# The ema similarity as a column of the key bank, weights issued after the first x tile, ema work behind the first moments

### Which function is being tuned?

```python
# x: (4, 4096, 1024); layer norm without weights ahead of each part
def attn(x):                       # x = layernorm(x)
    out = gelu(x)
    n = out / norm(out)
    ema_sim = n @ (ema / norm(ema))
    sim = n @ n.T                  # 4096 x 4096 for each sequence
    seq_sim = max over earlier tokens of sim   # token 0: ema_sim
    familiarity = w_seq * seq_sim + (1 - w_seq) * ema_sim
    gate = 1 - alpha + alpha * exp(-tau * familiarity)
    return out * gate
def ffn(x):                        # x = layernorm(x)
    g = softmax(x @ gate_w.T)      # 8 experts, rank 16
    t = einsum('nh,erh->ner', x, lora_U)
    return x @ weight.T + einsum('ne,eor,ner->no', g, lora_V, t) / 16
x = x + attn(layernorm(x))
x = x + ffn(layernorm(x))
```

### Which lines change?

`kT` gets two columns in front, which hold the normalised ema vector twice. For the 12 slots with m % 4 != 3 the first similarity step starts at column 0, so that the ema similarity is column 0 of its PSUM bank; all later own-key steps of these slots are shifted by two, and the last is two columns wider. The bank is free again only after `ema_column` has read it. Slots 3, 7, 11 and 15 keep the one-column matmuls. On GpSimd the weight DMAs are issued ahead of the first variance (`vPb` just behind it), the first of them once the first x tile has landed. On VectorE the ema and scalar work comes behind the first moments. The lists of all five engines are put in a new order, with other splits of the normalise and copy work between VectorE and ScalarE.

```diff
-NORM = "DDDDDAAAAAADDADAAAADAADDDADAAADA"
+NORM = "DDDDDDAAAAADAAAADDDADDDADAAADDAD"
...
+def with_ema(m):
+    return m % 4 != 3
...
-    kT = sb("kT", [128, NCHUNK, T], BF16)
+    kT = sb("kT", [128, NCHUNK, 2 + T], BF16)
...
+    def key_columns(m, i, s):
+        w = step_width(m, i)
+        if s == 0 and with_ema(m):
+            return 512 * i, w + (2 if i == NSTEP[m] - 1 else 0)
+        return 2 + 2048 * s + 512 * i, w
+    ema_unit = {2 * QF[m]: m for m in range(NP) if with_ema(m)}
...
# GpSimd
-        def weights():
+        def gate_weights():
             e.dma_start(ugb[:, :, :], ugd.rearrange("(c q) o -> q c o", q=128)).then_inc(d_ug, 16)
+        def base_weights():
+            e.wait_ge(d_xm[0], 16)
             e.dma_start(wTb[:, :, :], wtd.rearrange("(c q) o -> q c o", q=128)).then_inc(d_w, 16)
+        def lora_weights():
             e.dma_start(vPb[:, :], vpd).then_inc(d_vp, 16)
...
-        constants(); var1(0, 0); ema_norm(); rstd1(0, 0); shift1(0, 0); weights(); var1(0, 1)
-        floor1(0, 0); rstd1(0, 1); var1(1, 0); inverse1(0, 0); shift1(0, 1); rstd1(1, 0); var1(1, 1)
+        base_weights(); gate_weights(); var1(0, 0); lora_weights(); rstd1(0, 0); var1(0, 1)
+        shift1(0, 0); rstd1(0, 1); constants(); var1(1, 0); ema_norm(); shift1(0, 1); rstd1(1, 0)
...
# TensorE, similarity(m, i, s)
-            with_ema = s == 0 and i == min(1, NSTEP[m] - 1)
-            if with_ema and m >= 1:
-                e.wait_ge(q_ecol, m)
+            ema_alone = s == 0 and i == min(1, NSTEP[m] - 1) and not with_ema(m)
+            if ema_alone and m >= 4:
+                e.wait_ge(q_ecol, m - 3)
             if n >= 3:
                 e.wait_ge(q_red, n - 2)
+            if n - 3 in ema_unit:
+                e.wait_ge(q_ecol, ema_unit[n - 3] + 1)
+            query = 2 + 128 * m
             for c in range(NCHUNK):
-                mm = e.matmul(psq[:, n % 3, 0:w], kT[:, c, 128 * m:128 * m + 128],
-                              kT[:, c, 2048 * s + 512 * i:2048 * s + 512 * i + w], start=(c == 0),
-                              stop=(c == NCHUNK - 1 and not last), skip_group_check=True)
-                if with_ema:
-                    em = e.matmul(psm[:, 0:1], kT[:, c, 128 * m:128 * m + 128], emaf[:, c:c + 1],
+                mm = e.matmul(psq[:, n % 3, 0:w], kT[:, c, query:query + 128], kT[:, c, col:col + w],
+                              start=(c == 0), stop=(c == NCHUNK - 1 and not last), skip_group_check=True)
+                if ema_alone:
+                    em = e.matmul(psm[:, 0:1], kT[:, c, query:query + 128], kT[:, c, 0:1],
                                   start=(c == 0), stop=(c == NCHUNK - 1), skip_group_check=True)
...
# VectorE
-        stats(0, 0); ema_square(); moments(0, 0); ema_sum(); scalars(); stats(0, 1); ema_keys()
-        moments(0, 1); stats(1, 0); moments(1, 0); stats(1, 1); moments(1, 1); normalise(0, 0)
+        stats(0, 0); moments(0, 0); stats(0, 1); moments(0, 1); ema_square(); stats(1, 0); ema_sum()
+        moments(1, 0); stats(1, 1); scalars(); ema_keys(); moments(1, 1); stats(2, 0); normalise(0, 0)
...
```

More of the change, by code:

```diff
@@ L353, in pool_program @@
[L353 to L368, removed]
@@ new lines, in pool_program @@
+        rstd1(2, 1); shift1(2, 1); floor1(1, 1); inverse1(1, 1); var(3); floor1(2, 0); rstd(3)
+        inverse1(2, 0); shift(3); floor1(2, 1); inverse1(2, 1); gate_exp(0); var(4); rstd(4); floor(3)
+        shift(4); inverse(3); gate_exp(1); h_var(0); h_rstd(0); h_shift(0); gate_exp(2); floor(4)
+        inverse(4); var(5); rstd(5); h_var(1); shift(5); h_rstd(1); h_shift(1); gate_exp(3)
+        softmax_exp(0); h_var(2); h_rstd(2); h_shift(2); floor(5); inverse(5); var(6); rstd(6); shift(6)
+        softmax_exp(1); h_var(3); h_rstd(3); h_shift(3); gate_exp(4); floor(6); inverse(6); var(7)
@@ new lines, in pool_program @@
+        rstd(7); shift(7); softmax_exp(2); h_var(4); gate_exp(5); h_rstd(4); floor(7); h_shift(4)
+        inverse(7); var(8); rstd(8); shift(8); softmax_exp(3); h_var(5); h_rstd(5); gate_exp(6)
+        h_shift(5); floor(8); var(9); inverse(8); rstd(9); shift(9); softmax_exp(4); var(10); rstd(10)
+        floor(9); shift(10); inverse(9); gate_exp(7); h_var(6); h_rstd(6); floor(10); h_shift(6)
+        inverse(10); var(11); rstd(11); shift(11); softmax_exp(5); floor(11); inverse(11); var(12)
+        h_var(7); rstd(12); h_rstd(7); shift(12); h_shift(7); gate_exp(8); softmax_exp(6); floor(12)
@@ new lines, in pool_program @@
+        var(13); inverse(12); rstd(13); shift(13); h_var(8); h_rstd(8); h_shift(8); gate_exp(9); var(14)
+        rstd(14); floor(13); shift(14); inverse(13); softmax_exp(7); var(15); rstd(15); shift(15)
+        h_var(9); h_rstd(9); h_shift(9); gate_exp(10); floor(14); inverse(14); h_var(10); h_rstd(10)
+        softmax_exp(8); h_shift(10); lines(); gate_exp(11); floor(15); inverse(15); softmax_exp(9)
+        h_var(11); h_rstd(11); h_shift(11); gate_exp(12); softmax_exp(10); h_var(12); h_rstd(12)
@@ L373, in pe_program @@
+        h_shift(12); gate_exp(13); h_var(13); h_rstd(13); h_shift(13); softmax_exp(11); gate_exp(14)
+        softmax_exp(12); h_var(14); h_rstd(14); h_shift(14); softmax_exp(13); softmax_exp(14)
+        h_rstd(15); h_shift(15)
     def pe_program(e):
@@ L499, in lora_half @@
                      start=False, stop=True, skip_group_check=True).then_inc(t_out, 1)
-        ema_square_sum(); key_transposes(0, 0); similarity(0, 0, 0); key_transposes(0, 1)
+        ema_square_sum(); key_transposes(0, 0); key_transposes(0, 1); similarity(0, 0, 0)
         similarity(0, 0, 1); key_transposes(1, 0); key_transposes(1, 1); similarity(1, 0, 0)
-        similarity(1, 0, 1); key_transposes(2, 0); key_transposes(2, 1); similarity(2, 0, 0)
+        key_transposes(2, 0); similarity(1, 0, 1); key_transposes(2, 1); similarity(2, 0, 0)
@@ L504, in pe_program @@
         similarity(2, 0, 1); key_transposes(3, 0); key_transposes(3, 1); similarity(3, 0, 0)
[L505 to L527, removed]
@@ L540, in pe_program @@
-        z_transposes(14); similarity(15, 3, 1); lora_gate(14); base(13); lora_out(13); base(14)
-        gated_transpose(14); z_half(0); z_half(1); lora_out(14); lora_gate(15); base_half(0)
-        base_half(1); gated_transpose(15); lora_half(0); lora_half(1)
+        z_transposes(0); similarity(3, 0, 1); key_transposes(4, 0); lora_gate(0); base(0)
+        key_transposes(4, 1); similarity(4, 0, 0); z_transposes(1); similarity(4, 0, 1)
+        gated_transpose(0); similarity(4, 1, 0); similarity(4, 1, 1); z_transposes(2); lora_out(0)
@@ new lines, in pe_program @@
+        lora_gate(1); key_transposes(5, 0); base(1); key_transposes(5, 1); gated_transpose(1)
+        similarity(5, 0, 0); lora_out(1); lora_gate(2); similarity(5, 0, 1); key_transposes(6, 0)
+        similarity(5, 1, 0); similarity(5, 1, 1); base(2); key_transposes(6, 1); gated_transpose(2)
+        similarity(6, 0, 0); lora_out(2); z_transposes(3); similarity(6, 0, 1); similarity(6, 1, 0)
+        key_transposes(7, 0); lora_gate(3); similarity(6, 1, 1); key_transposes(7, 1); base(3)
+        z_transposes(4); similarity(7, 0, 0); gated_transpose(3); similarity(7, 0, 1); lora_out(3)
@@ new lines, in pe_program @@
+        z_transposes(5); lora_gate(4); similarity(7, 1, 0); key_transposes(8, 0); similarity(7, 1, 1)
+        similarity(8, 0, 0); key_transposes(8, 1); base(4); gated_transpose(4); similarity(8, 0, 1)
+        key_transposes(9, 0); lora_out(4); lora_gate(5); similarity(8, 1, 0); key_transposes(9, 1)
+        similarity(8, 1, 1); key_transposes(10, 0); similarity(8, 2, 0); base(5); key_transposes(10, 1)
+        gated_transpose(5); similarity(8, 2, 1); similarity(9, 0, 0); lora_out(5); z_transposes(6)
@@ new lines, in pe_program @@
+        similarity(9, 0, 1); key_transposes(11, 0); lora_gate(6); similarity(9, 1, 0)
+        key_transposes(11, 1); similarity(9, 1, 1); similarity(9, 2, 0); z_transposes(7)
+        similarity(9, 2, 1); similarity(10, 0, 0); base(6); key_transposes(12, 0); gated_transpose(6)
+        similarity(10, 0, 1); key_transposes(12, 1); lora_out(6); lora_gate(7); similarity(10, 1, 0)
+        z_transposes(8); similarity(10, 1, 1); key_transposes(13, 0); similarity(10, 2, 0)
+        similarity(10, 2, 1); base(7); key_transposes(13, 1); similarity(11, 0, 0); gated_transpose(7)
@@ new lines, in pe_program @@
+        similarity(11, 0, 1); lora_out(7); z_transposes(9); similarity(11, 1, 0); lora_gate(8)
+        similarity(11, 1, 1); similarity(11, 2, 0); key_transposes(14, 0); similarity(11, 2, 1)
+        similarity(12, 0, 0); key_transposes(14, 1); gated_transpose(8); similarity(12, 0, 1)
+        similarity(12, 1, 0); lora_gate(9); z_transposes(10); similarity(12, 1, 1); similarity(12, 2, 0)
+        similarity(12, 2, 1); base(8); gated_transpose(9); similarity(12, 3, 0); lora_out(8)
+        similarity(12, 3, 1); similarity(13, 0, 0); similarity(13, 0, 1); key_transposes(15, 0)
@@ new lines, in pe_program @@
```

(148 more changed lines are left out.)

101 lines of the change are left out of this document (17 added, 84 removed).

### What does the profiler show before the change?

The page is one execution under the profiler, slowest core; times in us unless marked ns, Lnnn a source line. Parts: engine busy times, 40 slices in busy tenths (PEclk is TensorE's granted clock), DMA queues, the critical chain, the costliest instruction groups (busy, mean ns, idle before and its releaser), DMA issues.

```text
span 259.0 us, 5514 instructions; the slowest of 8 cores (255.5 to 259.0 us)
## 1 busy us (share of the span) xinstructions
PE 222.9 (86%) x1618; PEld 127.0 (49%) x1618; DVE 194.6 (75%) x454; ACT 142.1 (55%) x181; POOL 106.1 (41%) x205
## 2 busy tenths in 40 slices
PE   0002478799999999999999999999999999999993
PEld 0002365456575655555655555555564545544441
DVE  0487888999899989999999975967747554484742
ACT  2049898897799899794953529497130110001030
POOL 0396745555756545545273631434122402201400
PEclk9999997999999999999999999999999999999999
DMA  4799999400535712912602020202000101120033
GB/s 113 258 343 178 232 251 244 107 4 38 208 108 221 246 79 84 329 80 82 245 1 84 1 84 0 85 0 84 0 3 0 81 30 54 81 84 0 0 121 127
DMA packets 10174, 28.27 MB, mean 109 GB/s; under 512 B 2720, under 2 KB 2720, under 8 KB 10144
## 3 DMA queue, kind: packets, MB, share of 16 engines
q1 hardware_dynamic: 7632, 25.27, 27.2%
q0 software_dynamic: 2224, 2.64, 7.2%
q10 hardware_dynamic: 288, 0.01, 0.1%
HBM read 22.16 MB, written 8.39 MB: 118 GB/s over the span
## 4 chain that ended last, share of the span: by engine, by line
PE 81%; issue 6%; DMA 3%; DVE 3%; POOL 3%; ACT 1%; DVEq 1%; ACTq 0%; POOLq 0%
PE psq L417 45%; PE psb L459 19%; PE ptr L392 5%; DMA emacb<-emac 3%; PE psf L442 3%; PE ptr L399 2%; PE psb L473 2%; PE psb L493 1%; PE psq L459 1%; PE psq L426 1%; DVE kT L595 1%; DVE st L579 1%; DVE st L578 0%; POOL inv L270 0%; POOL ugb L246 0%
## 5 line engine op out<-in xcount | busy, mean ns | idle before, releaser
L417 PE MATMUL psq<-kT 128*128 128x512 bf16 (+3 forms) x640 | 133.4, 353 | 3.1 <-ACT kT L836 1.8
L417 PEld LDWEIGHTS psq<-kT 128*128 128x128 bf16 x640 | 60.4, 100 | 55.7 <-issue 4.9
L606 DVE TENSOR_REDUCE cmax<-psq 128x1 f32<-128x512 f32 (+3 forms) x80 | 48.2, 604 | 25.7 <-PE psq L417 17.4
L459 PE MATMUL psb<-wTb,z2T 128*128 128x512 bf16 x224 | 50.6, 379 | 0.0
L320 POOL TENSOR_TENSOR lexp<-cE,lsub 128x8 f32<-128x8 f32 x15 | 25.4, 1696 | 51.4 <-DVE lsub L667 51.2
L392 PE MATMUL ptr<-identb,ktok 128*128 128x128 bf16 x256 | 21.4, 232 | 16.9 <-DVE ktok L589 11.0
L459 PEld LDWEIGHTS psb<-wTb,z2T 128*128 128x128 bf16 x224 | 21.4, 98 | 23.5
L815 ACT ACTIVATE gm<-xm,nb,rs 128x1024 f32<-128x1024 f32 x15 | 18.5, 1236 | 22.8 <-DMA y<-gm 10.6
L392 PEld LDWEIGHTS ptr<-identb,ktok 128*128 128x128 bf16 x256 | 17.6, 104 | 21.5 <-issue 18.0
L855 ACT ACTIVATE tgTb<-psf 128x128 bf16<-128x128 f32 x16 | 4.4, 274 | 40.7 <-PE psf L464 40.7
L848 ACT ACTIVATE z2tok<-gm,hnb,hrs 128x1024 bf16<-128x1024 f32 x15 | 18.5, 1234 | 10.9 <-POOL hnb L313 10.9
(11 more groups left out here) (119 smaller groups left out, 314.5 us busy)
## 6 DMA issues: line engine op xcount, KB each, us to landing
xm<-x SPq DMA_DIRECT2D x16, 512.0 KB, 7.5
xo<-x SPq DMA_DIRECT2D x16, 512.0 KB, 8.2
y<-gm SPq DMA_DIRECT2D x15, 512.0 KB, 2.7
wTb<-wt POOLq DMA_DIRECT2D x1, 2048.0 KB, 34.0
y<-gm SPq DMA_DIRECT2D x2, 256.0 KB, 2.1
ugb<-ug POOLq DMA_DIRECT2D x1, 272.0 KB, 13.0
vPb<-vp POOLq DMA_DIRECT2D x1, 256.0 KB, 34.5
identb<-ident SPq DMA_DIRECT2D x1, 32.0 KB, 9.6
```

The lines of the kernel that those rows point to most:

```text
L417: mm = e.matmul(psq[:, n % 3, 0:w], kT[:, c, 128 * m:128 * m + 128], kT[:, c, 2048 * s + 512 * i:2048 * s + 512 * i + w], start=(c == 0), ...
L459: e.matmul(ps[:, o, :], z2T[:, m % 2, c, :], wTb[:, c, 512 * o:512 * o + 512], start=(c == 0), stop=False, skip_group_check=True)
L606: e.reduce_max(cmax[:, m, 2 * i + s:2 * i + s + 1], psq[:, n % 3, 0:w], axis=AX.X).then_inc(q_red, 1)
```

### How long did it take before?

| what | before |
|---|---|
| median of 3 runs | 260.77 us |
| profiled execution, its span on the slowest core | 260.52 us, 259.0 us |
| busy share PE, DVE, ACT, POOL | 86%, 75%, 55%, 41% |
| chain that ended last, PE's share | 81% |
| PE busy of the 10 us 40 to 50, 50 to 60 | 8.54 us, 9.71 us |
| PE busy of the 50 us 100 to 150, 150 to 200 and the 40 us 200 to 240 | 50.00, 50.00, 40.00 us |
| first base matmul (L459) starts | 53.01 us |
| one-column ema matmuls (L421) | 128, 173 ns each |
| issue of the weight DMAs on POOL: ugb, wTb, vPb | at 13.54, 14.66, 15.55 us; 1.12, 0.90, 0.56 us |
| issue to landing: ugb, wTb, vPb | 13.0, 34.0, 34.5 us |

### Faster or slower?

Change in run time: +2.0%.

The changed kernel takes 266.01 us (median of 4 runs, 264.01 to 267.2) against 260.69 us before: ratio 1.0196, 95% interval 1.0126 to 1.0265. It is slower, by 1.3 to 2.7%. The profiled execution took 265.74 us, its slowest core 264.1 us.

What follows compares the result with a forecast made beforehand. TensorE sets the end; before its work is continuous it waits for keys, bounded by ScalarE's gelu and square passes. 260.8 - 3.0 (front) - 1.8 (one-column matmuls) = 256.0 us, range 252.0 to 259.3.

Steps and rivals of the forecast that it cites:

- Where the time is set: Whole kernel: the end is when TensorE's work becomes continuous plus the work left; its chain of waits is 81% TensorE.
- The first gelu: Front, ScalarE: without VectorE's 2.37 us ema wait, it should start near 10.8 us, 2.6 us earlier than 13.40.
- the second: Front, second gelu: idle 2.99 us behind a shift after three weight issues; moving it puts ScalarE's stream about 4 us earlier.
- I count 3.0 us of it as kept: Front: of about 4 us gained by ScalarE's stream, 3.0 us shortens the kernel, as DMA has little to spare.
- The way to the other side: Front: early weights hold back x tiles of slots 2 and 3 by about 5 us; about 261.5 us, slower 0.08.
- The ema column: Similarity steps: dropping separate one-column matmuls saves 0.2 us per eight pairs, 1.8 us over nine slots where TensorE is continuous.

### Why was the prediction wrong?

**Main cause.** The weight DMAs, moved from 13.5 to 15.6 us up to 5.2 to 7.4 us, take DMA time from the x tiles of slots 2 and 3, which are needed first. With the weights issued at 15.7 to 17.7 us again and all else of the change kept, the kernel took 259.6 us, not 266.0; with that one move made alone in the kernel before, it took 267.7 to 269.2 us, not 260.75. On their slowest cores these two kernels with early weights wait over 7 us at one go for slot 2's own tile (7.4 and 7.6 us); with the weights late again the longest wait for an own tile is 0.5 us on the slowest core, and no core waits over 1.7 us for that tile.

**Where the time is set: right.** The prediction said that the end is the moment at which TensorE's work becomes continuous plus the work left. From the first base matmul to the end it is 205.8 to 207.5 us (mean of the cores) in all six kernels measured here, which are the two of the diff and four variants; that matmul's start moves from 49.8 to 59.3 us.

**The first gelu: the number by luck, the second about right.** The first was predicted near 10.8 us and measured at 10.51 us (13.40 before), but not by the way that was forecast. The moments were to end at 8.4 us and ended at 6.26 us, because the first x tile came 2.2 us earlier on that core (4.66 for 6.86 us); GpSimd then waited 1.41 us for the second tile's moments and issued a third weight DMA (0.60 us) ahead of the shift that gelu needs. The landing of that tile differs by 2 to 3 us between cores; in the mean of the eight cores the first gelu came 0.9 us earlier (11.14 for 12.02), not 2.6. The second came 3.7 us earlier in the mean (13.76 for 17.49), where about 4 were forecast.

**"I count 3.0 us of it as kept": the step that failed.** The sum took the 4 us that ScalarE's stream of gelus was to gain as a gain of TensorE, less 1 us for DMA. It also took that stream as the limit of TensorE's start. In fact the x tiles became the limit: the moments of slot 2's own tile waited 7.39 us for it, ScalarE idled 5.03 us before slot 2's gelu, which started at 25.52 us (24.35 before), and slot 3's started at 36.99 us (30.50 before). In place of 3.0 us gained, the first base matmul came 3.8 us later in the mean of the cores (54.90 for 51.14) and 5.5 us later on the slowest. Even with late weights the front gains 1.4 us (49.78 for 51.14), not 3.0. The sign was there in the trace of before, a DMA share of 1.08 between 20 and 30 us. The share after is 1.04 and the base weights landed 20.8 us ahead of their first use, so the tiles gave way to bytes that could wait.

The Trainium skill, page "DMA: Bandwidth & Descriptors", section "Issuing engines are not separate DMA queues", says that DMAs started from different engines run on the same 16 DMA engines and interleave. The trace agrees: slot 2's own tile, issued by SyncE at 4.94 us, 0.24 us ahead of GpSimd's base weights, was waited for until 21.55 us, 16.6 us after its issue; in the kernel before, with no weights in the queue until 13.54 us, the same tile, issued at 8.41 us, was there within 10.2 us (its moments started at 18.64 us without a wait).

**The way to the other side: named, and too cheap.** The prediction's counter-case was this very one, early weights that hold back the x tiles of slots 2 and 3, at 261.5 us with a chance of 0.08 for slower. It took tiles 5 us late as little more than the loss of the 3.0 us gained; measured, the weights alone cost 6.4 us in the changed kernel and 8 us in the kernel before. The late tiles stopped more than VectorE's moments: the first normalise, ready at 14.78 us, stood behind them in VectorE's list until 22.76 us, and ScalarE later stood 5.56 us before a key copy. But that queueing is not shown to be the price: with the normalise and key copies of slot 0 put ahead of the late moments, the first normalise ran at 17.06 us and the kernel still took 267.3 to 268.0 us. How the loss divides between the tiles' lateness and what queues behind them stays open.

**The ema column: right, 1.8 us predicted, 1.5 measured.** With late weights, taking the column out of the bank again lengthened the stretch from the first base matmul to the end from 206.0 to 207.5 us (mean of the cores). The Trainium skill, page "TensorE: Matmul & The Clock Gate", section "Wait — 56ns, not 53.3ns?", states that matmuls never start closer than about 25 ns however few columns they have. The trace of before agrees: a pair of similarity and one-column matmul comes every 0.24 us, a similarity matmul alone every 0.216 us, so the one-column matmul adds 0.024 us.

**The column's gain is eaten by the new lists.** Changed and before differ by only 0.4 us in that stretch (205.8 and 206.2). With the weights late and the column taken out, the new lists took 207.5 us over it where the old ones, also without the column, took 206.2: they cost about 1.3 us there, nearly what the column gave. The prediction's sum had no term for the new order. On the slowest core of the changed kernel TensorE idles 1.06 us between 60 and 80 us (0.40 before) and 0.56 us between 150 and 200 us (none before). Which entries of the lists cause that was not tried.

### What carries over to other kernels?

Before a transfer is moved forward, look at the DMA share of the stretch it moves into and at the time of its first use: where the DMA engines are full (here a share of 0.91 to 1.08 from 10 to 40 us in the kernel before), an earlier transfer can make another one later, and here a weight that landed 20.8 us early was paid for by tiles that came late. Follow a late input to the start of the work that sets the end, through all that stands behind it in the lists of the engines; putting ready work ahead of it did not win the time back here. Two runs that move only the transfer, back in the new kernel and forward in the old one, tell its share from the rest of a change.
